# Gate and up tiles cast straight into SBUF, and weights, q and k fetched ahead, in a fused attention and feed-forward kernel

### What does this kernel compute?

```python
xn = layernorm(x)                                   # x: (2, 16384, 1024)
s  = attn(xn)          # first 16384 rows of the overlapping windows are used
g  = silu(ffn(xn))
out = x + s * g

# attn: q1, q2: 16 heads of 64; k1, k2, v: 2 heads of 64; rope on q and k
#       windows of 256 rows, every 128 rows
a1 = softmax(q1w @ k1w.T * scale) @ vw
a2 = softmax(q2w @ k2w.T * scale) @ vw
s  = (a1 - lam * a2) @ Wout + bout

# ffn: int32 weights times 1/127, hidden 3072
h   = silu(xn @ wg.T) * (xn @ wu.T)
ffn = h @ wd.T
```

### Which lines change?

Phase one takes its row blocks in another order of sizes, with the four first chunks transposed before the first product. GpSimd's queue loads wk, wq and wv with a cast straight into SBUF (VectorE scales wk by 0.125), and ScalarE's conversions are gone, as are cin and cout. The down weights of 16 of the 24 blocks, three gate and up tiles into wgut, and tiles 16 to 23 into scr_gu are cast during phase one. In main, wgut has four buffers; tiles 0 to 15 are cast straight into SBUF in group one, and the odd ones again in group two; SyncE stores the even ones to scr_gu from wgut in group one and the odd ones in group two. The copies of q to scr_q go in two transfers for each row block instead of eight, a load of q takes four instead of one; k is copied in two parts; the waits for both at the start of main stand later.

```diff
-TB = [(0, 128), (128, 512), (640, 512), (1152, 512), (1664, 512)]
+TB = [(0, 512), (512, 512), (1024, 512), (1536, 512), (2048, 128)]
+NDA = 16
+NWB = 4
+NPRE = 16
+def cast_tile(i):
+    grp, m = divmod(i, 24)
+    return m < NPRE and (grp == 0 or (grp == 1 and m % 2 == 1))
+def stored_tile(i):
+    grp, m = divmod(i, 24)
+    return m < NPRE and grp == m % 2
+def loads_upto(i):
+    return sum(not cast_tile(j) for j in range(i % NWB, i + 1, NWB))
+def stores_upto(i):
+    return sum(stored_tile(j) for j in range(i % NWB, i + 1, NWB))
+def cast_lead(i):
+    return 2 if i >= NWB and stored_tile(i - NWB) else 3
...
-    scr_q = ap("scr_q", [ACH, 128, 2, 1024], BF16, "Internal")
+    scr_q = ap("scr_q", [ACH, 2, 128, 1024], BF16, "Internal")
...
+        def load_q(e, b):
+            e.wait_ge(s_qs[min(b // 4, NTB - 1)], 16 * 2)
+            for hh in range(2):
+                for half in range(2):
+                    r0 = hh * 64 + half * 32
+                    e.dma_start(out=q_sb[b % 2][r0:r0 + 32].rearrange("p i b s t -> p i (b s t)"),
+                                in_=scr_q[b, half].rearrange("(i h r) x -> h r i x", i=2, h=2)[hh]
+                                ).then_inc(s_qb[b % 2], 16)
...
# proj, gpsimd
+                    e.dma_start(out=wk_sb[:].rearrange("p k n -> p (k n)"), in_=wk_f).then_inc(s_wk, 16)
+                    def load_wq(t):
+                        e.dma_start(out=wq_sb[:, t].rearrange("p k n -> p (k n)"),
+                                    in_=wq_f[t * 128:(t + 1) * 128, :]).then_inc(s_wq[t], 16)
...
+                    load_wq(0)
+                    for i in range(5):
                         rsqrt(i)
+                        if i < 4:
+                            load_wq(i + 1)
+                    for t in range(5, NPS):
+                        load_wq(t)
+                    e.dma_start(out=wv_sb[:].rearrange("p k n -> p (k n)"), in_=wv_f).then_inc(s_wv, 16)
...
+                        if pp >= 9 and pp % 3 == 2 and (pp - 9) // 3 < NDA // 2:
+                            i = 2 * ((pp - 9) // 3)
+                            e.dma_start(out=wdA[:, i:i + 2, :],
+                                        in_=wd_i[128 * i:128 * i + 256, :].rearrange("(k p) n -> p k n", p=128)
+                                        ).then_inc(s_wd, 16)
+                        if pp in (27, 30, 33):
+                            m = (pp - 27) // 3
+                            e.dma_start(out=wgut[m][:].rearrange("p k n -> p (k n)"),
+                                        in_=wgu_i[m * 128:(m + 1) * 128, :]).then_inc(s_cv[m], 16)
+                        if pp >= 10 and pp % 3 == 1 and (pp - 10) // 3 < 24 - NPRE:
+                            m = NPRE + (pp - 10) // 3
+                            e.dma_start(out=scr_gu[m * 128:(m + 1) * 128, :],
+                                        in_=wgu_i[m * 128:(m + 1) * 128, :]).then_inc(s_pre[m - NPRE], 16)
...
# proj, sync
+                            e.dma_start(out=scr_q[b0:b0 + n, half].rearrange("j r x -> r j x"),
+                                        in_=rst[tb % 2][half][:, 0:n].rearrange("r j a t -> r j (a t)")
+                                        ).then_inc(s_qs[tb], 16)
...
+                        if pp == 16:
                             for b in range(2):
+                                load_q(e, b)
+                        if pp == 31:
+                            copy_k(0, 0, 2048, 3)
+                    copy_k(1, 2048, AW, 4)
                     store_q(NTB - 1)
-                    for i in range(3):
-                        e.wait_ge(s_cs[i], 16 * ((NG1 - 1 - i) // 3 + 1))
...
# proj, tensor
-                    transposes(0)
+                    for i in range(4):
+                        transposes(i)
                     for tb in range(NTB):
-                        e.wait_ge(s_axv, 4 * tb + 1)
+                        e.wait_ge(s_axv, min(4 * tb + 4, ACH))
...
# main, gpsimd
-                        if s < 2 * (24 - NG1) and s % 2 == 0:
-                            m = NG1 + s // 2
-                            e.dma_start(out=scr_gu[m * 128:(m + 1) * 128, :],
-                                        in_=wgu_i[m * 128:(m + 1) * 128, :]).then_inc(s_cv[m - NG1], 16)
-                        if s < 24:
-                            e.dma_start(out=wdT[:, s, :], in_=wd_i[128 * s:128 * s + 128, :]).then_inc(s_wd, 16)
-                        if s == 24:
-                            e.dma_start(out=wout_sb[:],
-                                        in_=wout.rearrange("(k p) n -> p k n", p=128)).then_inc(s_wo, 16)
+                        for lead in (2, 3):
+                            if is_m(s) and m_index(s) + lead >= 3 and cast_tile(m_index(s) + lead) and \
+                                    cast_lead(m_index(s) + lead) == lead:
+                                i = m_index(s) + lead
+                                m = i % 24
+                                if i >= NWB:
+                                    e.wait_ge(s_up, i - NWB + 1)
+                                    if stored_tile(i - NWB):
+                                        e.wait_ge(s_cs[i % NWB], 16 * stores_upto(i - NWB))
+                                e.dma_start(out=wgut[i % NWB][:].rearrange("p k n -> p (k n)"),
+                                            in_=wgu_i[m * 128:(m + 1) * 128, :]
+                                            ).then_inc(s_cv[m] if i < 24 else s_cv1[m // 2], 16)
...
+                        if 5 <= s < 21 and s % 2 == 1:
+                            k = NDA + (s - 5) // 2
+                            e.dma_start(out=wd_block(k), in_=wd_i[128 * k:128 * k + 128, :]).then_inc(s_wd, 16)
+                        if 14 <= s < 22 and s % 2 == 0:
+                            k = s - 14
+                            e.dma_start(out=wout_sb[:, k:k + 2, :],
+                                        in_=wout[128 * k:128 * k + 256, :].rearrange("(k p) n -> p k n", p=128)
+                                        ).then_inc(s_wo, 16)
...
# main, sync
+                    def store_tile(i):
+                        m = i % 24
+                        e.wait_ge(s_cv[m] if i < 24 else s_cv1[m // 2], 16)
+                        e.dma_start(out=scr_gu[m * 128:(m + 1) * 128, :],
+                                    in_=wgut[i % NWB][:].rearrange("p k n -> p (k n)")).then_inc(s_cs[i % NWB], 16)
...
-                        if is_m(s) and m_index(s) + 2 < 24 * NGRP:
-                            load_tile(m_index(s) + 2)
+                        if is_m(s) and stored_tile(m_index(s)):
+                            store_tile(m_index(s))
+                        if is_m(s) and 3 <= m_index(s) + 3 < 24 * NGRP and not cast_tile(m_index(s) + 3):
+                            load_tile(m_index(s) + 3)
+                        if s == 8:
+                            e.wait_ge(s_qs[NTB - 1], 16 * 2)
+                            for i in range(2):
+                                e.wait_ge(s_kc[i], 16 * 8)
+                            for t in range(3):
+                                load_xw(t)
...
```

More of the change, by code:

```diff
@@ L34 @@
 NPP = 9 * NTB
-NG1 = 20
-NCV = 2 + NPS + NG1
-WV_T = 1 + NPS
+NDA = 16
[13 more added lines that the diff above has]
+    return 2 if i >= NWB and stored_tile(i - NWB) else 3
 def chunk_slot(i):
[L42 to L50, removed]
+    return 9 * ((i - 4) // 4) + 2 * ((i - 4) % 4) + 2
+STATS_AT = {chunk_slot(i) - 4: i for i in range(5, NCK)}
 SHIFT_AT = {p + 1: i for p, i in STATS_AT.items()}
[L52 to L55, removed]
+XT_AT = {chunk_slot(i): i for i in range(4, NCK)}
+LOADX_AT = {max(chunk_slot(i) - 8, 0): i for i in range(7, NCK)}
+assert len(LOADX_AT) == NCK - 7
 SPG = 32
@@ L150, in build_nc @@
         xn_fm = [sb("xn_fm0", [128, 8, TGRP], BF16)]
-        wgut = [sb(f"wgut{i}", [128, 16, 128], BF16) for i in range(2)]
+        wgut = [sb(f"wgut{i}", [128, 16, 128], BF16) for i in range(3)]
+        wdA = sb("wdA", [128, NDA, E], BF16)
         q_sb = [sb(f"q_sb{i}", [128, 2, 2, 4, 128], BF16) for i in range(2)]
@@ L156, in build_nc @@
         s_lamc = mksem("s_lamc")
-        s_kc = mksem("s_kc")
+        s_kc = [mksem(f"s_kc{i}") for i in range(2)]
         s_b3 = mksem("s_b3")
-        s_cs = [mksem(f"s_cs{i}") for i in range(3)]
         s_qs = [mksem(f"s_qs{i}") for i in range(NTB)]
-        s_w = [mksem(f"s_w{i}") for i in range(3)]
+        s_cv = [mksem(f"s_cv{i}") for i in range(NPRE)]
+        s_cv1 = [mksem(f"s_cv1_{i}") for i in range(NPRE // 2)]
+        s_pre = [mksem(f"s_pre{i}") for i in range(24 - NPRE)]
+        s_wd = mksem("s_wd")
         s_qb = [mksem(f"s_qb{i}") for i in range(2)]
+        def load_q(e, b):
[6 more added lines that the diff above has]
+                                ).then_inc(s_qb[b % 2], 16)
         s_lv = mksem("s_lv")
@@ L175, in build_nc @@
         s_tab = [mksem(f"s_tab{i}") for i in range(NTB)]
-        s_ci = [mksem(f"s_ci{i}") for i in range(3)]
-        s_cvt = mksem("s_cvt")
```

(148 more changed lines are left out.)

35 lines of the change are left out of this document (1 added, 34 removed).

### What did one profiled run look like?

The page is one execution under the profiler, slowest core; times in us unless marked ns, Lnnn a source line. Parts: engine busy times, 40 slices in busy tenths (PEclk is TensorE's granted clock), DMA queues, the critical chain, the costliest instruction groups (busy, mean ns, idle before and its releaser), DMA issues.

```text
span 1601.3 us, 27642 instructions; the slowest of 8 cores (1580.7 to 1601.3 us)
## 1 busy us (share of the span) xinstructions
PE 1472.7 (92%) x7490; PEld 614.9 (38%) x7490; DVE 986.9 (62%) x1801; ACT 838.7 (52%) x2476; POOL 743.3 (46%) x675
## 2 busy tenths in 40 slices
PE   3898956778999999999999999999999999999996
PEld 2444422223433443344334433343434333434442
DVE  4586726554478637863786378736873687357732
ACT  5554523544456535663566456645664566455641
POOL 2475615344355435543554345434543455354433
PEclk9899978889999999999999999999999999999998
DMA  9999999999189528952796179617961696157512
GB/s 290 309 337 322 297 241 140 214 162 165 56 217 234 122 60 204 229 140 60 191 237 146 41 191 244 154 23 192 255 151 34 181 247 168 35 164 202 128 24 79
DMA packets 234718, 275.74 MB, mean 172 GB/s; under 512 B 176900, under 2 KB 177157, under 8 KB 230792
## 3 DMA queue, kind: packets, MB, share of 16 engines
q1 hardware_dynamic: 229800, 263.47, 63.8%
q0 software_dynamic: 4768, 10.52, 5.1%
HBM read 206.25 MB, written 38.28 MB: 153 GB/s over the span
## 4 chain that ended last, share of the span: by engine, by line
PE 66%; DMA 5%; DVE 5%; issue 4%; POOL 4%; SPq 1%; ACT 1%; DVEq 0%; POOLq 0%; ACTq 0%
PE ps_f L843 21%; PE ps_f L815 15%; PE ps_f L824 15%; PE ps_m L877 7%; PE ps_s L788 4%; POOL p_sb L675 3%; DMA wgut<-scr_gu 2%; DVE negm L909 2%; PE ps_m L861 2%; DMA dT_sb<-d_sb 2%; PE ps_m L874 1%; SPq L737 1%; DVE u_sb L938 1%; DVE bnb L956 1%; DVE bnb L957 1%
## 5 line engine op out<-in xcount | busy, mean ns | idle before, releaser
L995 ACT ACTIVATE p_sb<-ps_s,negm 128x256 bf16<-128x256 f32 x1024 | 475.5, 473 | 342.4 <-DVE negm L909 340.7
L675 POOL TENSOR_TENSOR p_sb<-p_sb,rl 128x1024 bf16<-128x1024 bf16 x256 | 479.3, 1893 | 18.6 <-POOL rl L669 0.4
L815 PE MATMUL ps_f<-xn_fm,wgut 128*128 128x512 bf16 x1536 | 376.4, 389 | 40.1 <-DMA wgut<-scr_gu 40.0
L824 PE MATMUL ps_f<-xn_fm,wgut 128*128 128x512 bf16 x1536 | 367.9, 383 | 4.2 <-DVE u_sb L938 3.5
L909 DVE TENSOR_REDUCE negm<-ps_s 128x2 f32<-128x512 f32 x512 | 328.3, 683 | 68.1 <-PE ps_s L788 66.4
L843 PE MATMUL ps_f<-wdT,h_sb 128*128 128x512 bf16 x1536 | 345.5, 382 | 6.1 <-DMA wdT<-wd_i 6.1
L669 POOL TENSOR_TENSOR rl<-rz,lamc 128x8 f32<-128x8 f32 x128 | 26.6, 208 | 692.0 <-DVE rz L916 692.0
L1014 ACT ACTIVATE tnh<-ps_f,zbias 128x512 f32<-128x512 f32 x256 | 175.6, 686 | 225.2 <-PE ps_f L843 193.2
L824 PEld LDWEIGHTS ps_f<-xn_fm,wgut 128*128 128x128 bf16 x1536 | 150.8, 99 | 195.0 <-issue 22.7
L815 PEld LDWEIGHTS ps_f<-xn_fm,wgut 128*128 128x128 bf16 x1536 | 136.9, 99 | 223.9 <-issue 92.8
L843 PEld LDWEIGHTS ps_f<-wdT,h_sb 128*128 128x128 bf16 x1536 | 145.7, 98 | 188.0 <-issue 23.5
(11 more groups left out here) (79 smaller groups left out, 913.1 us busy)
## 6 DMA issues: line engine op xcount, KB each, us to landing
wgut<-scr_gu SPq DMA_DIRECT2D x192, 512.0 KB, 4.8
cin<-wgu_i SPq DMA_DIRECT2D x20, 1024.0 KB, 13.1
xw<-x_ffn SPq DMA_DIRECT2D x32, 512.0 KB, 5.9
out<-xw SPq DMA_DIRECT2D x32, 512.0 KB, 3.0
xc<-x_ffn SPq DMA_DIRECT2D x28, 512.0 KB, 5.0
scr_gu<-cout SPq DMA_DIRECT2D x20, 512.0 KB, 13.9
xa_f<-x_attn SPq DMA_DIRECT2D x17, 512.0 KB, 13.0
q_sb<-scr_q SPq DMA_DIRECT2D x17, 512.0 KB, 6.6
```

Source lines behind the costliest of these rows:

```text
L675: e.tensor_tensor(p4, p4, rl[:, (u // 2) % 4, i:i + 4].unsqueeze(2).to_broadcast([128, 4, 256]), ALU.mult).then_inc(s_sc, 1)
L815: ins = e.matmul(ps_f[gate_use(i) % 3][:], wgut[i % 3][:, k, :], xn_fm[grp % 2][:, k, :], start=(k == 0), stop=(k == 7))
L824: ins = e.matmul(ps_f[(gate_use(i) + 1) % 3][:], wgut[i % 3][:, 8 + k, :], xn_fm[grp % 2][:, k, :], start=(k == 0), stop=(k == 7))
L995: ins = e.activation(p_sb[u % 4][:, h, p, :], ps_s[(2 * u + h) % 3][:, p, :], AF.Exp, bias=negm[:, u % 4, i:i + 1], scale=1.0, accum_out=z ...
```

### What were the times without the change?

| what | value |
|---|---|
| time, median of 3 runs | 1597.66 us (1597.57 to 1607.59) |
| profiled execution, its own time | 1602.86 us |
| its span, slowest of 8 cores | 1601.3 us (the cores: 1580.7 to 1601.3) |
| TensorE matmul busy | 1472.7 us, 92% |
| VectorE, ScalarE, GpSimd busy | 62%, 52%, 46% |
| chain that ended last | PE 66%, DMA 5%, DVE 5%, GpSimd 4%, issue 4% |
| DMA | 275.74 MB, mean 172 GB/s; software queue 10.52 MB |
| load of a 1024 KB gate and up tile into cin, issue to landing | 13.1 us |

### What happened to the run time?

The edit cost 0.61% of the run time.

Over 20 runs of each kernel the changed one takes 1610.68 us (median), the kernel before 1602.38 us; the ratio is 1.0061, 95% interval 1.0034 to 1.0088. It is 0.6% slower, where 3% faster had been forecast. (The ratio leaves out executions in which one die runs at a lower clock; the medians do not.) The profiled execution took 1607.56 us, with spans of 1582.2 to 1606.0 us.

The account below looks back on a forecast made before the run. TensorE was taken to bound the steady kernel, starved before that while the DMA engines are full. The terms 25 + 5 + 25 - 3 = 52 us, taken from 1597.7 us, gave about 1546 us, range 1505 to 1585.

Parts of the forecast that it names:

- 25 us in phase one: Phase one: 19.4 us of weight waits plus a few from a lighter queue, less a later first matmul; 25 us back.
- 5 at the change of phase: Start of main: the third wgut wait and the k and q copies go early; 5 us gained.
- 25 in group one: Group one: fewer bytes moved, but casts read four bytes an element with two or three steps of lead; 25 us back.
- minus 3 in group two: Group two: casts and stores are added there; 3 us lost.
- TensorE's waits for converted weights: Phase one: TensorE's waits for converted query weights, 19.4 us in all, were counted as gained.
- The loss by the chunks: Start of phase one: the first matmul now needs four chunks, a deduction from the 25 us, not sized alone.
- The lighter queue: Phase one: a lighter queue was to give a few us beyond the 19.4 us of weight waits.
- half of the excess: Group one: 217 us against 167 us for each other group, some 50 us too long; about half given back, 25 us.
- The other side: Group one: late casts hold GpSimd's in-order work, 40.0 us of tile waits double, phase one gains nothing; about 1638 us; slower 0.07.

### Why was the prediction wrong?

The forecast was 1546 us, 52 us less, as a sum of 25 us in phase one, 5 at the change of phase, 25 in group one and minus 3 in group two. The kernel became 0.6% slower. By the medians of eight cores phase one fell short of its term by 24 us, group two by 18 and group one by 16.5; the change of phase did 2.5 us better.

**The main cause of the loss is the second cast of the odd tiles in group two, with the stores that go with it.** Group two grew from 162.7 to 183.9 us, 21.2 us, on the median of eight cores, and with nothing but those casts and stores replaced by plain loads (of the even neighbour's tile, so the odd tiles were never stored) it took 162.9 us and the whole kernel 1585.11 us, a ratio to before of 0.9895 (0.985 to 0.994). The step that failed is the term for casts and stores added in group two, 3 us, seven times too little: it had no working, in a stretch that seemed to have DMA to spare (a share of 0.69), and no wait of a cast for the store ahead of it. The price is not easily moved: with the odd tiles stored in group one too, and no second cast, group two took 163.2 us, but group one 217.2 instead of 198.6 us and the whole a ratio of 1.0036. With the casts kept and only their stores dropped (the whole at a ratio of 0.9993), which also lets each cast be issued three steps ahead instead of two and without a wait for a store, group two took 169.9 us: 14.0 us go with filling, using and storing the same buffer in turn, 7.0 us with the casts. A cast was seen to land after 16.19 us where two steps, of about 4 to 6 us each, had been left for it. Which share of the 14 us belongs to the lead, to the stores' traffic and to SyncE's queue, held until a cast has landed (12.3 us of group two on the mean of eight cores), stays open.

**Phase one: forecast 25 us back, measured 0.8 us.** The step that failed was to take TensorE's waits for converted weights as time gained, and to give the weights fetched ahead no cost of their own. Those waits, 22.5 us of TensorE on the mean of eight cores (19.3 for query weights, 3.2 for key weights), did go away. But TensorE then waited 22.0 us instead of 7.4 for rope on VectorE, and 18.9 us instead of 11.1 for normalised chunks to transpose: 22.4 us more. The loss by the chunks was named but taken for small: with four of them to be normalised and transposed first, the first product starts at 24.0 us, not 15.2. The loss by rope came in large part from the weights fetched ahead: with them moved out of phase one, TensorE waited 10.0 us for rope, and the last projection ended at 188.2 us instead of 203.4, 15.2 us earlier. VectorE was held up in two ways: on one core the last row chunks landed after a median of 27.9 us instead of 8.0, and its 21 small bias instructions took 18.4 us (mean of eight cores) instead of 6.3. How the 15.2 us divide between the two is not known. The lighter queue that the forecast counted on came only in part: the packets took 185 of some 209 us of phase one, against 211 of 216 before.

**Change of phase: forecast 5 us, measured 7.5.** Right: TensorE's wait at the start of main fell from 10.3 to 4.4 us on the mean of eight cores.

**Group one: forecast 25 us back, measured 8.5.** The forecast assumed that half of the excess would go as the waits for tiles shrank. Those waits were read rightly; what it left out is a wait that took their place. Waits for tiles did fall, from 33.3 to 11.4 us on the mean of eight cores, and those for down weights from 5.1 us to nothing. But waits for the transposed d rose from 1.5 to 20.0 us. That this goes with the stores out of the landing buffers was shown by storing all sixteen tiles in group one instead of eight: the wait for d rose to 36.8 us, that for casts stayed near 10, and group one took 217.2 us. The stores stand ahead of the transposes in SyncE's queue. The late transposes were issued some 8 us after their d was finished in both kernels, but they took 9.3 us to land with eight tiles stored and 14.4 us with sixteen: the further loss came after the issue, not from a queue that stood longer. A small part of the size is the choice of core: the 217 us of group one in the forecast came from the slowest core, while the median of the eight was 207.1 us, an excess of 44 us over group two and not 50.

**The other side.** The strongest way named was that cast tiles land later than their lead and tile waits double, 1638 us. Two of its parts came true: phase one gained next to nothing, and casts landed later than their lead, though in group two. The tile waits of group one did not double; they fell to a third. The range, 1505 to 1585 us, was too low as a whole, and without the loss in group two the kernel would only have come to its upper end (1585.11 us). Its gains were added up stage by stage, while the packets' time over phase one and the first two groups hardly changed, 489 us before, 485 us after, as the mean of 16 engines; that this sum decides the time was not tried.

### What carries over to other kernels?

When a change moves transfers, add up the time of DMA packets by stage before and after; if the sum stays, the question is only which stage can hide it, and a stage in which TensorE is full (busy 196.57 of 200 us) gives back what another gained. Do not price a cast by the bytes that it writes: here a megabyte of the software queue took 1.7 times the packet time of one of the hardware queue. When a wait is taken away, look for the wait that stands right behind it: here rope and late chunks took over 22.4 us from 22.5 us of weights. A store-back from a buffer that is also the landing place of the next cast makes a chain of landing, use and store: give it as many steps as that chain measures under load.

### What was not expected of the hardware?

- A cast of a tile, 1 MB of int32 to 512 KB, took a median of 10.9 us to land over the whole run on the slowest core, and up to 19.0 us in group two of core 2, against 4.5 us for a plain 512 KB load (median of the slowest core). The Trainium skill, "DMA: Bandwidth & Descriptors", section "Anatomy of one DMA", fits a transfer of GpSimd's path by 2.0 us plus bytes over 436 GB/s; by that estimate even the wide side of a cast would take 4.4 us. The measurement decides: beside the other traffic of this kernel it was over twice as long.
- A wait cost more than its length here. The eight products of a gate that takes 1.83 us in the chain of waits took 2.99 us at 457.52 us, behind the wait for the transposed d on core 2: from 458 to 461 us the granted clock was 0.51, the lower of its two levels (1.2 GHz). The granted clock of group two as a whole was 0.95 where it had been 1.00, and some 3 of its 21.2 us are not idle time.
- A small instruction of VectorE can wait for GpSimd's: the one that makes the bias of the normalisation, 128 elements, took 0.35 us at most in the kernel before. In the changed kernel 67 of 168 took over 0.6 us, up to 2.05 us, each beside two of GpSimd's rope additions in a row and ending with the second. Why they meet there and not before was not tried.
